# Key projection one step later, score units in groups of two with the diagonal first

### What does this kernel compute?

```python
x = x + holo(layernorm(x), Wk, Wv, Wo, gate, freqs)   # phases, cumulative sums over rows
x = x + layernorm(x) @ sign(weight).T
x = x + attention(layernorm(x), Wq, bq, Wk, bk, Wv, bv, Wo, bo)   # causal
x = x + layernorm(x) @ sign(weight).T
# holo, per head and channel: k = exp(10j * (x @ Wk)); v = x @ Wv; r = exp(1j * t * freqs)
# out = g0 * Re(cumsum(v * r) * conj(r)) / sqrt(t)
#     + g1 * Re(cumsum(v * conj(k_of_row_before)) * k) / sqrt(t);  holo = out @ Wo
```

### What does the change do?

The key projection of a chunk leaves its step and is executed in the next one, between `wo` and the transposes for `ff`; the last one follows the last step. The normalised rows get two buffers in turn, and three f32 work buffers become one. `ff` and the value projection move two slices later, and their parts on VectorE and ScalarE with them; the slice's sums are split, with work of other stages laid between. The order in the ring, the casts of the weights and the first loads follow. In the attention a pair's diagonal units come first, and units run in groups of two: two scores, pieces, then the two value products of the group before. The diff, cut to its core:

```diff
-    return c, n // (4 * c + 4), n % (4 * c + 4)
+    p, i = n // (4 * c + 4), n % (4 * c + 4)
+    return c, p, (4 * c + i if i < 4 else i - 4), i
...
-    return (3, 0 if p == 6 else 4, 4 if p == 0 else 3, 3 if p == 7 else 4)[c]
-
-
-def e_at(n):
-
-    if n >= NU:
+    if c == 0:
+        return (1, 2)
+    if c == 1:
+        return (0, 0, 0, 0) if p == 6 else (1, 1, 1, 1)
+    if c == 2:
+        return (1, 1, 1, 0, 1, 0) if p == 0 else (0, 1, 0, 1, 0, 1)
+    return (0, 1, 0, 1, 0, 1, 0, 0) if p == 7 else (0, 1, 0, 1, 0, 1, 0, 1)
...
+RING_SEQ = [("wo", 0), ("ff", 0), ("vv", 0), ("q", 0),
+            ("wo", 1), ("k", 0), ("ff", 1), ("vv", 1), ("q", 1),
+            ("wo", 2), ("k", 1), ("ff", 2), ("vv", 2), ("q", 2), ("k", 2),
+            ("wo", 3), ("ff", 3), ("vv", 3), ("q", 3), ("k", 3), ("wob", 0), ("out", 0)]
+NCAST = 6
...
-        JUNK = cut(2048)
+        FR = cut(1024).bitcast(F32)
...
+        XN2 = (XNS[:, 0:4096], XNS[:, 4096:8192])
...
+        PB, XN = XN2
...
-            for j in range(NCH - 1):
-                if j > 0:
-                    load_w(5 * j + 3)
+
+            def store_k(j, b):
+                s.wait_ge(a_k, j * 8 + b + 1)
+                store_qk(j, 8 + b)
+
+            def early(i):
+
+                if i == 0:
+                    s.wait_ge(t_kr, 32)
+                    s.wait_ge(t_v, 32)
+                    load_k(0)
+                elif i < 3:
+                    for p in range(4 * i - 4, 4 * i):
+                        load_q(0, p)
+                elif i == 3:
+                    load_v(0)
+
+            for k in range(1, NCH):
+                j = k - 1
+                if k > 1:
+                    load_w(5 * k - 3)
+                    if k == 2:
+                        keep_w(5)
+                    for b in range(8):
+                        store_k(k - 2, b)
+                    load_w(5 * k - 2)
...
-                if j > 0:
-                    load_w(5 * j + 4)
+                if k == 1:
+                    keep_w(3)
+                load_w(5 * k - 1)
...
-                load_w(5 * j + 5)
...
+                if k > 1:
+                    load_w(5 * k)
+                for b in range(8):
+                    s.wait_ge(a_q, j * 8 + b + 1)
                     store_qk(j, b)
...
+                    if k == 3 and b >= 2:
+                        early(b - 2)
+                load_w(5 * k + 1)
+            for b in range(8):
+                store_k(2, b)
+            load_w(17)
...
+            def cast_wv(h):
                 g.dma_start(
                     out=WV.rearrange("p (g c) -> p g c", c=1024)[:, :, h * 256:h * 256 + 256],
                     in_=wv_d.rearrange("(g p) c -> p g c", p=128)[:, :, h * 256:h * 256 + 256]
                 ).then_inc(d_wv[h], 16)
+
+            g.wait_ge(d_x[0], 16)
+            cast_wv(0)
+            for t in range(4):
+                root(t)
+            for h in range(1, 4):
+                cast_wv(h)
...
-                    if k == 1:
-                        g.wait_ge(t_ff, 8)
-                        g.wait_ge(d_ws[1], 16)
-                        cast_w(ring(4), wkb_d, d_rc[4])
                     ln(2, k - 1, 1)
-                    if k == 1:
-                        cast_w(wob_s, wob_d, d_wob)
                 if k < NCH - 1:
                     ln(0, k + 1, 0)
+                    if k == 1:
+                        g.wait_ge(t_vv, 8)
+                        g.wait_ge(d_ws[2], 16)
+                        cast_w(ring(5), wkb_d, d_rc[5])
                     ln(0, k + 1, 1)
                     turn(k)
+                if k == 2:
+                    cast_w(wob_s, wob_d, d_wob)
...
             def av(n):
-                c, p, kt = unit(n)
-                if kt >= 4 * c:
-                    t_.wait_ge(p_sel, 4 * (c * 8 + p) + kt - 4 * c + 1)
-                else:
+
+                c, p, kt, i = unit(n)
+                if i < 4:
+                    t_.wait_ge(p_sel, 4 * (c * 8 + p) + i + 1)
+                elif n >= NU - 2:
                     t_.wait_ge(a_exp, n + 1)
...
+                        if k > 0:
+                            wo(j, 0)
                     if s < 7:
                         kr(k, s + 1)
-                    if k > 0 and s in (1, 2):
-                        tr(1, n_tr2(j, 2 * s - 2), j, 2 * s - 2)
-                        tr(1, n_tr2(j, 2 * s - 1), j, 2 * s - 1)
-                    if k > 0 and s in (3, 4):
-                        tr(2, n_tr3(j, 2 * s - 6), j, 2 * s - 6)
-                        tr(2, n_tr3(j, 2 * s - 5), j, 2 * s - 5)
-                    if k < NCH - 1 and s >= 6:
-                        tr(0, n_tr1(k + 1, 2 * s - 12), k + 1, 2 * s - 12)
-                        tr(0, n_tr1(k + 1, 2 * s - 11), k + 1, 2 * s - 11)
+                    if k > 0 and s == 0:
+                        wo(j, 1)
                     if s < 7:
                         vp(k, s + 1)
                     if k > 0:
                         if s == 0:
-                            for t in range(4):
-                                wo(j, t)
+                            wo(j, 2)
+                            wo(j, 3)
                         elif s < 3:
-                            ff(j, 2 * s - 2)
-                            ff(j, 2 * s - 1)
+                            if k > 1:
+                                for b in range(4 * s - 4, 4 * s):
+                                    qk("k", j - 1, b)
+                            tr(1, n_tr2(j, 2 * s - 2), j, 2 * s - 2)
+                            tr(1, n_tr2(j, 2 * s - 1), j, 2 * s - 1)
                         elif s < 5:
-                            vv(j, 2 * s - 6)
-                            vv(j, 2 * s - 5)
-                        else:
-                            for b in ((0, 1, 2, 3), range(4, 9), range(9, 16))[s - 5]:
-                                qk(j, b)
+                            ff(j, 2 * s - 6)
+                            ff(j, 2 * s - 5)
+                        elif s < 7:
+                            vv(j, 2 * s - 10)
+                            vv(j, 2 * s - 9)
+                        if s in (4, 5):
+                            tr(2, n_tr3(j, 2 * s - 8), j, 2 * s - 8)
+                            tr(2, n_tr3(j, 2 * s - 7), j, 2 * s - 7)
+                        elif s == 6:
+                            qk("q", j, 0)
+                            qk("q", j, 1)
+                        elif s == 7:
+                            qk("q", j, 2)
+                            qk("q", j, 3)
+                    if k < NCH - 1 and s == 7:
+                        tr(0, n_tr1(k + 1, 0), k + 1, 0)
+                        tr(0, n_tr1(k + 1, 1), k + 1, 1)
+                    if k > 0 and s == 7:
+                        for b in range(4, 8):
+                            qk("q", j, b)
+                    if k < NCH - 1 and s == 7:
+                        tr(0, n_tr1(k + 1, 2), k + 1, 2)
+                        tr(0, n_tr1(k + 1, 3), k + 1, 3)
+            for b in range(8):
+                qk("k", 2, b)
...
-            for n in range(NU + 2):
-                if n < NU:
-                    scores(n)
-                if n >= 2:
-                    av(n - 2)
-                for m in e_at(n):
+            for g in range(NU // 2 + 1):
+                if g < NU // 2:
+                    scores(2 * g)
+                    scores(2 * g + 1)
+                for m in e_at(g):
                     piece(m)
+                if g > 0:
+                    av(2 * g - 2)
+                    av(2 * g - 1)
...
             def frac(k, s):
-                i = k * 8 + s
-                v.wait_ge(a_t, i + 1)
-                if i > 0:
-                    v.wait_ge(a_ab, i)
-                v.scalar_tensor_tensor(FR, TB, MAGIC, PKV[:, 0:512], ALU.subtract, ALU.subtract
+                v.wait_ge(a_t, k * 8 + s + 1)
+                v.scalar_tensor_tensor(FR, FR, MAGIC, PKV[:, 0:512], ALU.subtract, ALU.subtract
...
-                v.tensor_tensor(q[:, 2:4], twice(v0, 512), rot, ALU.mult).then_inc(v_p, 1)
-                v.tensor_tensor(q[:, 0:2], twice(v1, 512), sc[:, :, 0:512], ALU.mult
-                                ).then_inc(v_p, 1)
-                v.wait_ge(v_p, b + 3)
+                v.tensor_tensor(q_[:, 2:4], twice(v0, 512), rot, ALU.mult).then_inc(v_p, 1)
+                v.wait_ge(v_p, b + 1)
                 if k > 0:
                     v.wait_ge(p_car, k)
                 scan(2)
                 scan(3)
+                if k == 0:
+                    v.memset(sc[:, :, 0], 0.0).then_inc(v_p, 1)
+                else:
+                    v.tensor_copy(sc[:, :, 0], last).then_inc(v_p, 1)
                 v.wait_ge(v_p, b + 4)
+                v.wait_ge(a_c, i + 1)
+                v.tensor_copy(last, sc[:, :, 512]).then_inc(v_p, 1)
+                v.tensor_tensor(q_[:, 0:2], twice(v1, 512), sc[:, :, 0:512], ALU.mult
+                                ).then_inc(v_p, 1)
...
```

(187 more changed lines are left out.)

198 lines of the change are left out of this document (91 added, 107 removed).

### What did one profiled run look like?

How to read it: one execution, slowest core, us unless ns; L and a number is a source line. 1 busy time by engine, 2 the same in 40 slices (tenths; PEclk the granted TensorE clock), 3 DMA queues, 4 the chain that set the end, 5 groups by cost and what they waited for, 6 DMA issues and landing times.

```text
span 1073.6 us, 14706 instructions; the slowest of 8 cores (1056.8 to 1073.6 us)
## 1 busy us (share of the span) xinstructions
PE 833.1 (78%) x4021; PEld 339.7 (32%) x4096; DVE 626.3 (58%) x1002; ACT 596.6 (56%) x833; POOL 194.0 (18%) x345
## 2 busy tenths in 40 slices
PE   1463488827888979889777789977989898999876
PEld 1121234403434434434323333322333232333223
DVE  5588758817479974889557733435324432443154
ACT  3485735406644575355335555555777788778710
POOL 3001122201121110220023211133023122330010
PEclk9977689868989999899889999989999999999989
DMA  9929435996622634244792203220121012100001
GB/s 249 174 35 197 83 157 118 181 192 214 216 79 88 235 108 178 81 155 158 228 331 93 94 26 132 85 89 6 49 89 50 6 45 79 40 1 40 20 21 79
DMA packets 43007, 120.82 MB, mean 113 GB/s; under 512 B 3504, under 2 KB 22960, under 8 KB 39728
## 3 DMA queue, kind: packets, MB, share of 16 engines
q1 hardware_dynamic: 32528, 105.19, 28.8%
q0 software_dynamic: 10400, 14.68, 9.3%
HBM read 97.32 MB, written 39.32 MB: 127 GB/s over the span
## 4 chain that ended last, share of the span: by engine, by line
PE 43%; issue 16%; ACT 14%; DVE 12%; DMA 7%; POOL 6%; SPq 1%; ACTq 1%; DVEq 0%; POOLq 0%
PE PTR L571 11%; PE PJB L729 7%; PE PKV L564 6%; ACT R L1254 4%; DMA v_s<-R 3%; PE PKV L707 3%; PE PJA L707 3%; PE PJB L564 3%; PE PJA L571 2%; PE PJB L571 2%; PE PJA L564 2%; DVE R L829 2%; PE PTR L579 2%; PE PTR L564 2%; DMA R<-wv 2%
## 5 line engine op out<-in xcount | busy, mean ns | idle before, releaser
L729 PE MATMUL PJB<-R 128*128 128x512 bf16 (+3 forms) x617 | 170.4, 355 | 47.3 <-POOL R L536 29.9
L564 PE MATMUL PKV<-R 128*128 128x512 bf16 x494 | 140.8, 439 | 42.8 <-DVE R L807 21.8
L1254 ACT ACTIVATE R<-PKV 128x1024 bf16<-128x1024 f32 x128 | 131.0, 1023 | 49.4 <-PE PKV L707 48.3
L1254 ACT ACTIVATE R<-PJA 128x1024 bf16<-128x1024 f32 x96 | 98.2, 1023 | 27.9 <-PE PJA L707 27.8
L579 PE MATMUL PTR<-IDENTB,LNB 128*128 128x128 bf16 x512 | 46.4, 251 | 85.1 <-DVE LNB L877 63.6
L536 POOL TENSOR_SCALAR_AFFINE_SELECT R<-R 128x256 bf16<-128x256 bf16 x128 | 56.0, 448 | 269.0 <-ACT R L1254 226.3
L571 PE MATMUL PTR<-RING,XN 128*128 128x512 bf16 x376 | 92.3, 390 | 6.7 <-DVE XN L1023 5.7
L564 PEld LDWEIGHTS PKV<-R 128*128 128x128 bf16 x512 | 55.6, 111 | 118.8 <-issue 79.3
L707 PE MATMUL PKV<-R 64*128 64x512 bf16 (+1 forms) x320 | 60.3, 370 | 23.7 <-ACT R L1254 17.2
L1256 ACT ACTIVATE R<-PJA 128x768 bf16<-128x768 f32 x64 | 38.1, 596 | 64.0 <-PE PJA L707 62.2
L729 PEld LDWEIGHTS PJB<-R 128*128 128x128 bf16 x640 | 37.3, 97 | 108.8 <-issue 105.7
(11 more groups left out here) (126 smaller groups left out, 1387.0 us busy)
## 6 DMA issues: line engine op xcount, KB each, us to landing
X<-x SPq DMA_DIRECT2D x16, 512.0 KB, 11.8
RING<-wsg_s SPq DMA_DIRECT2D x4, 2048.0 KB, 9.5
x_s<-X SPq DMA_DIRECT2D x12, 512.0 KB, 3.3
RING<-woa_s SPq DMA_DIRECT2D x3, 2048.0 KB, 10.2
RING<-wvb_s SPq DMA_DIRECT2D x3, 2048.0 KB, 8.0
RING<-wq_s SPq DMA_DIRECT2D x3, 2048.0 KB, 8.0
RING<-wkb_s SPq DMA_DIRECT2D x3, 2048.0 KB, 10.1
RING<-x_s SPq DMA_DIRECT2D x12, 512.0 KB, 3.3
```

Of the source, the lines that this page charges most:

```text
L564: ins = t_.matmul(out, w[:, i * 1024 + c0:i * 1024 + c0 + 128], src[:, i * 512:i * 512 + 512], start=(i == 0), stop=(i == 7))
L729: ins = t_.matmul(PO2[h][:, q0:512], VS[kt // 4][:, va + h * 64:va + h * 64 + 128], pb[:, h * 512:h * 512 + nq], start=(kt == 0), stop=(kt ...
L1254: s_.activation(pb, ps[:], AF.Exp, scale=0.125).then_inc(a_exp, 1)
```

### How long did it take before?

| what | before |
|---|---|
| time, median of 3 runs (lowest to highest) | 1072.89 us (1072.89 to 1076.34) |
| the profiled execution's own time | 1075.17 us |
| its span, slowest core (all cores) | 1073.6 us (1056.8 to 1073.6) |
| TensorE matmuls busy | 833.1 us, 78% |
| VectorE busy | 626.3 us, 58% |
| ScalarE busy | 596.6 us, 56% |
| GpSimd busy | 194.0 us, 18% |
| granted TensorE clock, cores' means | 0.915 to 0.922 |

### Faster or slower?

The edit saved 2.8% of the run time.

| what | before | after |
|---|---|---|
| time, median of 4 runs (lowest to highest) | 1074.62 us (1072.89 to 1076.71) | 1044.61 us (1042.41 to 1046.20) |
| ratio to before, 95% interval | | 0.9719 (0.9689 to 0.9748) |
| the profiled execution's own time, span of its slowest core | 1075.17, 1073.6 us | 1046.20, 1044.7 us |
| first score of the attention, mean of 8 cores | 523.6 us | 533.4 us |
| last value product less first score, slowest core | 491.2 us | 459.1 us |

The kernel became 30 us faster, 2.8%. Some executions of a kernel fall into a slower state, with a lower granted clock on one die; all times and ratios in this document are those of the others. The two traces split the gain at once. On the slowest cores the attention is 32 us shorter, and all that lies ahead of it is 4 us longer (10 us on the mean of the cores).

What follows compares the result with a forecast made beforehand. TensorE, in program order, was taken to lose time to waits in the steps and attention, with VectorE's work unchanged. 32 + 18 + 5 + 20 - 10 = 65 us, from 1072.9 to 1008 us, range 965 to 1048 us.

Steps and rivals of the forecast that it cites:

- 55 us from the steps: Steps before the attention: 32 us from the transposes' wait, 18 from the value-bank wait, 5 from the query wait.
- 10 us from the attention: Attention: 20 us back from mask waits with diagonal units first, less 10 us of new exponential waits.
- The transposes' wait: Second and third step: TensorE's 63.6 us in 16 waits for VectorE's normalised rows, half given back, 32 us.
- The single wait of 21 us: Before the attention: TensorE's one 21.0 us wait for a value-projection bank held by VectorE; 18 us taken back.
- The wait for the first queries: TensorE's 6.4 us wait for the first query load; loads issued earlier give 5 us back.
- 20 - 10 us forecast: Attention: diagonal first hides masks, 20 us back; two score banks with groups of two add 10 us of waits.
- The way to slower that was named: Steps' slices: shared phase buffer closes a ScalarE-VectorE chain, 2 us more in each of 32 slices; slower 0.11.

### Why the direction was right, and the size and the place wrong

The forecast was 1008 us, 65 us less than before: 55 us from the steps and 10 us from the attention. Measured was 30 us less, 1044.61 us. The main cause is the attention's units in groups of two: with that alone the old kernel took 1047.53 us, and with the attention's whole part and none of the steps' 1045.53 us. The steps ahead of the attention (four, one for each chunk of 512 rows, of eight slices each) brought nothing: the first score of the attention came at 533.4 us on the mean of the cores, after 523.6 us before. So the direction came out right by luck as far as the steps go, and in the attention for another reason than the one given.

**The transposes' wait (32 us forecast) was not given back; this is the step that failed.** The forecast took half of TensorE's 63.6 us of waits for normalised rows as time, because the deferred key blocks would be put in front of the transposes. That wait became 75.9 us. Two things were wrong. First, little of it lay where the blocks go. In the kernel before, 20.1 us of the 63.6 us lie in the first step, which has no key blocks to take in; in front of the transposes ahead of which the deferred blocks come to stand, TensorE waited only twice, 4.95 us each time:

```profile
313.95 1.86 PE L579 MATMUL PTR<-IDENTB,LNB 128*128 128x128 bf16 x16 [4.95 <-DVE LNB L877]
440.31 1.86 PE L579 MATMUL PTR<-IDENTB,LNB 128*128 128x128 bf16 x16 [4.95 <-DVE LNB L877]
```

The blocks do fill these; after the change, in the third step, two transposes' waits of 1.1 and 0.8 us are left there:

```profile
296.12 1.33 PE L633 MATMUL PTR<-IDENTB,LNB 128*128 128x128 bf16 x16 [1.13 <-DVE LNB L972]
308.57 1.33 PE L633 MATMUL PTR<-IDENTB,LNB 128*128 128x128 bf16 x16 [0.76 <-DVE LNB L972]
```

Second, a wait of TensorE is not the length of a step. VectorE's 98 us of work in the third step stayed, its idle time grew from 28 to 34 us on the slowest cores, and the step from 126.5 to 132.5 us on the mean of all. Over the three steps VectorE waits 29.2 us for GpSimd's statistics instead of 22.9 (at most 7.6 us at once, in a step's last slice, instead of 4.5) and 37.3 us for ScalarE's phases instead of 30.1. The same change had put `ff` and the value projection two slices later and the normalisation for the next chunk into the last slice, where TensorE now waits 6.0 us for its rows. Which of these moves costs how much was not tried. With the key projection at the end of its own step the new order took 1084.75 us, but mostly because the blocks then hold up the start of the next step (VectorE's waits for phases grew to 74.7 us, while the transposes' wait of TensorE grew to 103.6 us); that does not measure what the filled waits are worth.

**A cost was left out: the last key projection.** It has no next step to go to. Its eight blocks, 13.8 us at full rate (an estimate: sixteen matmuls start 3.45 us apart from the next sixteen), and the late query blocks run after VectorE has finished, and the gap from the last slice to the first score grew from 6.2 to 25.7 us. The deferral is not alone to blame: with the key projection at the end of its own step, and so behind the last slice as well, the gap was 24.3 us. Putting the attention's first loads back behind the key stores shortened it by about 5 us only.

**The single wait of 21 us (18 us forecast) did go.** The value stores no longer queue beside the cast of the last output weights. With the attention's part and only that cast moved, on the old steps, the second step fell from 147.3 to 129.3 us, VectorE's wait for the stores from 23.7 us in the kernel before to 4.5 us, and two runs took 1021.45 and 1032.95 us, less than the whole change. In the whole change the second step fell only to 135.2 us, and the third gave 6 us back.

**The wait for the first queries (5 us forecast) was replaced.** The first score now waits 5.4 us for ScalarE to read out the last key blocks.

**In the attention (20 - 10 us forecast) the reason was wrong and the gain three times as large.** The masks' waits did go, but waits of 47 us for exponentials took their place; the forecast had 15.2 us there, and 10 more. What it missed is that TensorE's own work shrinks: 0.75 us instead of 0.86 us for a unit, 0.11 us in each of 320 units, 35 us (an estimate) if all saved as much as the full ones. With the diagonal first and units one by one a unit still took 0.86 us and the kernel 1064 to 1068 us. Only the grouping brings the 0.75 us. The clock has a share: the granted clock of the attention was 0.95 and 0.96 with units one by one and 0.97 to 0.99 in groups. By 0.96 before and 0.98 after on the slowest cores, some 20 and 9 us of time at full clock were lost, so up to some 10 of the 32 us come with the clock.

**The way to slower that was named, one buffer for the fractional phase, did not bring 2 us in each slice.** In the first step the fourth to sixth slices, which hold little but the sums, take 9.7, 9.3 and 9.3 us before and 9.6 us each after. In the later steps VectorE's waits for phases grew by 7 us in all; how much of that is the buffer was not tried.

### What carries over to other kernels?

Do not book an engine's wait as time before you have looked where it lies and whose idle time sets the length of the stage. Here only 10 of 64 us of waits lay where the moved work came to stand, and VectorE, whose rows TensorE was waiting for, was idle no less. Work that is deferred by one step has to be paid after the last one; ask what runs beside it there. And where two kinds of matmul alternate, price one round from start to start in the order of time, and try the same work in groups before hunting for waits.

### What did the runs show of the hardware?

Two full score pairs and four value products take 1.50 us when grouped and 1.72 us (2 x 0.86) when alternated. That is 0.22 us for two changes of kind fewer, 0.11 us for each change between 64-row and 128-row matmuls. The value products themselves do not become cheaper: four in a row and the change to a score take 0.96 us, two and the change 0.53 us, so two more add 0.43 us in full. Nor is it the wait for the exponential that the new code leaves out ahead of most value products: the first of them starts 0.33 us after a score pair with that wait in the program and 0.32 us without.

The Trainium skill, page "TensorEngine Tiling (Array Packing)", section "Key Properties", says that a change of tiling mode, unlike a change of tile alone, drains TensorE. The traces agree in so far as the second of two adjacent score pairs starts 0.22 us after the first, and a value product 0.32 us after a score pair. No run here tells the draining from the loading of the weights.

The granted clock was 1.00 in the stretches that the 0.86 and 1.50 us are read from, so the shorter unit is not a matter of the clock. Here a wait also cost clock. These are sixteen matmuls of key blocks in the gap before the attention, after the change, then sixteen more after a wait of 4.0 us, and the second stretch with the columns as above:

```profile
514.87 3.62 PE L618 MATMUL PJB<-XNS,RING 128*128 128x512 bf16 x16
...
526.22 6.31 PE L618 MATMUL PJB<-XNS,RING 128*128 128x512 bf16 x16 [4.03 <-ACT R L1285]
```

```profile
526.20:532.60 6.40, 6.31 (x16) 2.08 (x16) 0.00 (x0) 0.45 (x1) 0.00 (x0) 0.57 0.88 198
```

The second sixteen took 6.31 us instead of 3.62 us, at a granted clock of 0.57, so most of the time at 1.2 GHz.
